# Constant rows of an attention operand filled by ScalarE, router logits shifted in PSUM, and a new word order in a fused attention and mixture-of-experts kernel

## The chip, the cores and the metric

The kernel runs on one core of one Trainium2 chip. The metric is the device time of one execution in microseconds (us). Engines go by the profile's names: PE is TensorE's matmuls, PEld its weight loads, DVE is VectorE, ACT is ScalarE, POOL is GpSimd, SP is SyncE, which here only issues transfers. A letter q behind an engine (SPq, ACTq) means its issuing of DMAs.

## The reference, cut to what matters

The input x is 16 sequences of 512 tokens with 128 channels. The first half is attention with 16 heads of 8 channels, rotary positions and a causal mask; the second half is a mixture of experts.

```python
x = x + _layernorm(attn(_layernorm(x), Wq, bq, Wk, bk, Wv, bv, Wp, bp))
x = x + _layernorm(ffn(_layernorm(x), gate_w, gate_b, w1, b1, w3, b3, w2, b2, ...))
# in ffn:
logits = xf @ gate_w + gate_b
scores = softmax(logits)                    # 16 experts
top_vals, top_idx = top_k(scores, 2)
a = silu(xf @ w1[e] + b1[e]) * (xf @ w3[e] + b3[e]);  y = a @ w2[e] + b2[e], weighted by cw
z = silu(xf @ sw1 + sb1) * (xf @ sw3 + sb3) @ sw2 + sb2    # shared expert
```

## The kernel before, in words

A batch is one sequence: four tiles of 128 tokens. The kernel has two stages. The first takes the 16 batches through attention, the router, the placing of each token's row in a scratch sorted by expert, and the shared expert. The second (from about 850 us on) runs the experts block by block over the sorted rows and sums the tokens' results at the end. The change touches the first stage.

**Words.** The first stage is software-pipelined by a text. `ORDER` is a list of words, and every engine walks the same list (`body(i)` over `steps_at(i, B)`), doing for each word its own share and skipping words in which it has none. A word such as `s2.0` is a step: `s` is the kind, 2 the group, 0 the number within it. A number behind `@`, or else the table `OFFSET`, says which batch it works on, relative to iteration i. `START` stands in place of `ORDER` in the first iteration, `DRAIN` in the last, and `CLOSING` (`ORDER` with two words moved) in the last but one. The engines aren't in step with each other: they meet only in semaphores, and each keeps the order of the text on its own queue.

The words that the prediction speaks of:

- `X` transposes the normalised batch (PE), ACT copies it to `xnT`. `V` and `Q` are the projections. `Q`'s bias is added by DVE into `front`, `cos` (DVE) and `sin0` to `sin3` (POOL) and `R` (POOL) make the rotation, `T` transposes its result (PE, then ACT and DVE write `spread`), and SP stores it in `parts_scratch` and reads it back in the layout of the scores (`shuffle`).
- `p0` to `p23` are scores of the first pass, of which only the row maxima are wanted: PE makes a product, DVE reduces it (line 1320). `M0`, `M1` transpose the maxima of half the heads (PE, copied by ACT), `N0`, `N1` are DVE's share of that (line 1325), and SP then carries them by four DMAs (line 623) into `qk_rounded`, where the second pass reads them: `M0`/`N0` for the half whose second pass begins at `s0.0` of the next iteration, `M1`/`N1` for the half whose second pass begins at `s2.0` of the same iteration. `s2.0` waits on PE for these four transfers (semaphore `m_in`).
- `s0.0` to `s3.5` are scores of the second pass: PE, then the exponential on ACT (line 983), then POOL's causal mask (`mask`, line 890). `v0.0` to `v3.3` are the products with the values: four weights of 32 columns each, into four groups of 32 PSUM partitions. `heads` brings their result back.
- `Y`, `W`, `zstats`, `zrstd`, `Z`, `residual` finish the attention; `rstats`, `rrstd`, `rnormal` normalise for the router; `rX` transposes; `rL` makes the router's logits. `choose` is DVE's bias and shift of them (function `shifted_logits`), `rexp` ACT's exponential, `chosen` DVE's softmax and top 2. `K` and `place` rank the tokens, `d0` to `d7` are POOL's indirect DMAs into the sorted scratch.
- `U0` to `U2` are the shared expert's first products; ACT and DVE (`G`) work on them, POOL (`H`) multiplies; `D` is the second product, 12 matmuls in the text and 24 in the trace.

**The PSUM ring.** The kinds `V X Q Y W T p rX rL U s D` write their product to one of three buffers of two PSUM banks (`wide0`, `wide1`, `scores_ps`), in turn, by the order of the words. So a product waits until the product three places before it has been read. `wide_free` (line 389) says which semaphore tells of that: for a `p` its maximum, for an `s` its exponential, for `rL` the semaphore `r_biased`.

**The start.** Rows 32 to 63 and 96 to 127 of `qk_rounded` hold constants (a staircase that makes the causal mask part of a matmul). POOL makes the pattern `stairs`, ACT copies it to heads 0 of two of the operands (line 959), and then ACT issues eight DMAs (line 965) that spread it over the 8 head columns, both sides and both parities of the buffer. Behind these eight issues on ACT's queue stands its first copy for a batch (line 1044, word `X`). SP issues the weight loads meanwhile, and behind them the fill of `sorted_scratch` (line 610) and the load of the second batch (line 659).

## Time and profile before

| | us |
|---|---|
| median of three runs | 1214.84 |
| lowest and highest | 1207.82, 1225.01 |
| the profiled execution, its own time | 1210.9 |
| its span, first to last instruction | 1209.2 |

Mean granted TensorE clock over the span: 0.938 of full speed. The profiled execution is 3.9 us (0.3%) under the median, and the three runs lie 17 us apart. The stretches of the span: a start up to about 150 us, a steady part up to 700 us in which the batches repeat with one period, four shorter periods up to about 850 us, then the experts and the sum over tokens. In a timeline row the first number is the start in us from the span's start, the second the duration, a name `a<-b` means that a is written from b, and the square bracket tells the engine's idle time ahead of the instruction and what ended it.

### The profile page before, as it was taken

What the parts mean: (1) busy time and instruction counts of PE and PEld (TensorE: products, weight loads), DVE (VectorE), ACT (ScalarE), POOL (GpSimd) and SP (SyncE); (2) the same over time, 40 slices, a digit from 0 to 9 for tenths busy, and PEclk for the clock granted to TensorE, in tenths of its full rate; (3) what the DMA queues carried; (4) which work ended last, traced back from release to release, by engine and by line L of the source; (5) the groups of instructions that cost most, each with busy time, mean ns of one, the idle gap of its engine ahead of it and who ended that gap; (6) DMA issues with size and microseconds to landing.
All of it is one profiled execution on the core that took longest, in us unless ns stands there. A gap on an engine that the chain in (4) does not pass through costs nothing.

```text
span 1209.2 us, 25499 instructions
## 1 busy us (share of the span) xinstructions
PE 1057.0 (87%) x8100; PEld 666.4 (55%) x8100; DVE 847.9 (70%) x2201; ACT 665.2 (55%) x1235; POOL 797.9 (66%) x949
## 2 busy tenths in 40 slices
PE   3279999999999999999999999998778788878896
PEld 1255555655655555556556566554456566656642
DVE  2276798888888888888888878763555565555534
ACT  1004667676676676766766766776234444444424
POOL 3534478787797787877977957667545555555547
PEclk8555899999999999999999999999789999999998
DMA  9643325324243253242442432417333333333266
GB/s 172 144 113 104 79 64 139 101 71 131 65 125 116 61 148 100 72 130 65 125 118 59 141 110 65 112 56 171 115 84 112 107 118 107 111 114 107 88 219 204
DMA packets 108168, 134.33 MB, mean 111 GB/s; under 512 B 15445, under 2 KB 79174, under 8 KB 103942
## 3 DMA queue, kind: packets, MB, share of 16 engines
q1 hardware_dynamic: 97222, 110.47, 33.8%
q0 software_dynamic: 8704, 18.17, 4.3%
q10 hardware_dynamic: 2112, 4.06, 1.6%
q8 instruction: 68, 1.11, 0.4%
q14 instruction: 62, 0.51, 0.1%
HBM read 76.80 MB, written 49.69 MB: 105 GB/s over the span
## 4 chain that ended last, share of the span: by engine, by line
PE 68%; DVE 12%; ACT 7%; issue 6%; POOL 2%; DMA 1%; SPq 0%; POOLq 0%; another core or an unknown queue 0%; ACTq 0%; DVEq 0%
PE wide L1664 12%; PE heads_ps L1521 10%; DVE mx L1320 6%; PE wide L1512 4%; PE scores_ps L1490 4%; PE wide L1549 4%; PE scores_ps L1512 3%; ACT values L983 3%; PE wide L1501 2%; PE scores_ps L1638 2%; PE wide L1553 2%; PE wide L1647 2%; PE wide L1585 2%; DVE lg L1149 2%; PE wide L1648 2%
## 5 line engine op out<-in xcount | busy, mean ns | idle before, releaser
L1320 DVE TENSOR_REDUCE mx<-wide 128x2 f32<-128x1024 f32 (+3 forms) x276 | 289.6, 1059 | 55.2 <-PE wide L1553 52.5
L983 ACT ACTIVATE values<-wide 128x1024 f32<-128x1024 f32 (+2 forms) x247 | 216.7, 881 | 77.3 <-PE wide L1512 72.1
L930 POOL DMA_INDIRECT token_scratch<-spread,e_id x144 | 138.2, 960 | 129.8 <-DVE spread L1360 69.6
L890 POOL TENSOR_SCALAR_AFFINE_SELECT values<-values 128x512 f32<-128x512 f32 x256 | 163.2, 647 | 82.8 <-ACT values L983 79.4
L1521 PE MATMUL heads_ps<-values 128*32 128x512 f32 (+3 forms) x2048 | 191.8, 459 | 1.2 <-POOL values L890 1.2
L879 POOL DMA_INDIRECT sorted_scratch<-zr,places x128 | 142.1, 1110 | 43.4 <-issue 27.6
L983 ACT ACTIVATE values<-scores_ps 128x1024 f32<-128x1024 f32 (+2 forms) x137 | 120.5, 880 | 60.7 <-PE scores_ps L1512 57.4
L1664 PE MATMUL wide<-qk,xnT 128*128 x288 | 114.4, 479 | 38.3 <-ACT xnT L1056 37.3
L1320 DVE TENSOR_REDUCE mx<-scores_ps 128x2 f32<-128x768 f32 (+3 forms) x108 | 107.9, 999 | 18.6 <-PE scores_ps L1553 16.9
L1512 PE MATMUL wide<-qk_rounded 34*128 34x384 f32 (+3 forms) x654 | 115.0, 391 | 4.5 <-DVE mx L1320 3.7
L900 POOL TENSOR_TENSOR front<-front,sin_sb 128x256 f32<-128x256 f32 x64 | 47.8, 760 | 103.0 <-DVE front L1299 103.0
L1549 PE MATMUL wide<-qk_rounded 34*128 34x128 f32 (+2 forms) x570 | 97.4, 348 | 9.6 <-ACT values L983 5.2
L1512 PEld LDWEIGHTS wide<-qk_rounded 34*128 34x128 f32 x654 | 57.4, 192 | 84.5 <-issue 33.9
L1553 PE MATMUL wide<-qk_rounded 60*128 60x128 f32 x754 | 88.7, 260 | 0.6
L1360 DVE TENSOR_SCALAR spread<-wide,e_w 128x128 f32<-128x128 f32 x144 | 49.9, 346 | 53.8 <-PE wide L1648 53.1
L1385 DVE SCALAR_TENSOR_TENSOR s_h<-s_th,wide 128x176 f32<-128x176 f32 x144 | 48.7, 338 | 48.5 <-ACT s_th L1073 28.6
L1490 PE MATMUL scores_ps<-hT,sw_sb 128*128 128x512 f32 (+1 forms) x140 | 70.6, 627 | 11.4 <-DVE mx L1320 9.9
L1549 PEld LDWEIGHTS wide<-qk_rounded 34*128 34x128 f32 x570 | 55.6, 192 | 45.2 <-issue 15.7
L1553 PEld LDWEIGHTS wide<-qk_rounded 60*128 60x128 f32 x754 | 71.7, 197 | 10.1 <-DVE mx L1320 5.0
L1073 ACT ACTIVATE s_th<-wide 128x176 f32<-128x176 f32 x144 | 45.5, 316 | 46.5 <-PE wide L1664 30.7
L1664 PEld LDWEIGHTS wide<-qk,xnT 128*128 128x128 f32 x288 | 44.2, 193 | 48.4 <-issue 48.2
L1521 PEld LDWEIGHTS heads_ps<-values 128*32 128x32 f32 x2048 | 43.6, 110 | 45.9 <-issue 26.0
(232 smaller groups left out, 2224.9 us busy)
## 6 DMA issues: line engine op xcount, KB each, us to landing
qk_rounded<-parts_scratch SPq DMA_DIRECT2D x256, 128.0 KB
parts_scratch<-spread SPq DMA_DIRECT2D x16, 1024.0 KB
qk<-sorted_scratch SPq DMA_DIRECT2D x144, 66.5 KB
front<-token_scratch SPq DMA_DIRECT2D x16, 512.0 KB, 4.8
xt<-attn_x SPq DMA_DIRECT2D x16, 256.0 KB
xr<-attn_x SPq DMA_DIRECT2D x16, 256.0 KB
x_scratch<-z SPq DMA_DIRECT2D x16, 256.0 KB
shared_scratch<-s_out SPq DMA_DIRECT2D x16, 256.0 KB
```

The source lines that it names most:

```text
L879: nc.gpsimd.indirect_dma_start(out=sorted_d[:, :], out_offset=bass.IndirectOffsetOnAxis(ap=places[e][:, n:n + 1], axis=0), in_=zr[e][:, n ...
L890: nc.gpsimd.affine_select(out=prob[n][:, :, 0:P], in_=prob[n][:, :, 0:P], compare_op=ALU.is_ge, fill=0.0, base=0, pattern=[[0, HG], [1, P] ...
L930: nc.gpsimd.indirect_dma_start(out=token_d[:, :], out_offset=bass.IndirectOffsetOnAxis(ap=e_id[j][:, k:k + 1], axis=0), in_=e_y[j][:, k, : ...
L983: nc.scalar.activation(free_ap(prob[kb][:, of_[0], :], [[2 * N, 2], [1, N * len(of_)]]), free_ap(unit[:, 0, :], [[512, 2], [1, N * len(of_ ...
L1320: nc.vector.tensor_reduce(free_ap(mx[:, c // 4 * 8 + c % 4, j:j + 1], [[NH // 4 * NT, 2], [NT, len(of_)]]), free_ap(unit[:, 0, :], [[512, ...
L1360: nc.vector.tensor_scalar(e_y[j][:, k, :], wide[n % 2][:, 1, 0:P], e_w[j][:, k:k + 1], None, ALU.mult).then_inc(e_ready, 1)
L1490: nc.tensor.matmul(unit[0:m, part, :], w[:, at:at + m], hT[:], start=True, stop=True).then_inc(done, 1)
L1512: last = nc.tensor.matmul(unit[:, side, k * N:(k + 1) * N], k_r[e][rows, c, kb * P:(kb + 1) * P], q_r[e][rows, c, kb * P:T], start=True, s ...
L1521: last = nc.tensor.matmul(heads_ps[32 * h4:32 * h4 + 32, n * P:T], vext[e][:, n, h4 // 2 * (NH // 2) + 2 * g + h4 % 2, :], prob[n][:, h4, ...
L1549: nc.tensor.matmul(unit[:, side, k * L:k * L + j * P], q_r[e][rows, c, j * P:L], k_r[e][rows, c, 0:j * P], start=True, stop=True)
L1553: last = nc.tensor.matmul(unit[:, side, k * L + j * P:(k + 1) * L], q_r[e][rows, c, j * P:L], k_r[e][rows, c, j * P:L], start=True, stop=True)
L1664: nc.tensor.matmul(wide[k % 2][:, 0, 0:2 * INTER], e_xT[k % 2][:], w13_sb[:, of[BG + k], :], start=True, stop=True).then_inc(e_up, 1)
```

## The change

It has four parts.

1. **Constant rows.** ACT fills all 8 head columns of the constant rows of the first two operands itself (two instructions of 32 partitions by 4096 elements in place of two of 64 by 512). Six DMAs of 32 rows by 4096 elements are left of the eight. Two are issued ahead of ACT's first `X` copy, and four behind it.
2. **Logits in PSUM.** `shifted_logits` adds the bias in place in PSUM and takes the maximum and the difference from there; only the difference is written to SBUF. The buffer of `rL` is released by `r_shifted`, two instructions later than by `r_biased`.
3. **Quarters.** A function `product` issues a product of 128 weight columns as four of 32 when its step is marked. `quarter_bridges` marks the words `V`, `Q`, `W` and `rL` where no more than four of them, and no other product, stand between two words `v` or `M`.
4. **A new order** in `ORDER`. `START` and `DRAIN` are as before.

```diff
+BRIDGES = ("V", "Q", "W", "rL")
+OTHER_PRODUCTS = ("s", "p", "K", "U", "D", "X", "T", "Y", "rX", "heads")
+LONGEST = 4
+def quarter_bridges(steps):
+    between = None
+    for step in steps:
+        if step.what in ("v", "M"):
+            for word in between or ():
+                word.quartered = len(between) <= LONGEST
+            between = []
+        elif step.what in OTHER_PRODUCTS:
+            between = None
+        elif step.what in BRIDGES and between is not None:
+            between.append(step)
+    return steps
...
-    "p16 R@4 U0@-1 G0@-1 D mask2.0@1 Q@4 H1@-1 s3.5 rrstd@0 p17 "
+    "chosen s3.5 p16 Q@4 G0@-1 U0@-1 H1@-1 D p17 rrstd@0 "
...
-                           rX=r_xT_ready, rL=r_biased, D=s_out_ready)
+                           rX=r_xT_ready, rL=r_shifted, D=s_out_ready)
...
             for n in range(2):
-                nc.scalar.activation(qkr[0:HALF_ROWS, n, 0, :], free_ap(stairs[:, n, :], [[0, NT], [1, P]]), ACT.Copy).then_inc(stairs_set, 1)
+                nc.scalar.activation(free_ap(qkr[ROWS:HALF_ROWS, n, 0, :], [[P, NH // 2 * NT], [1, P]]),
+                                     free_ap(stairs[ROWS:HALF_ROWS, n, :], [[0, NH // 2 * NT], [1, P]]), ACT.Copy).then_inc(stairs_set, 1)
+            def constant_rows(e, side):
+                for n in range(2):
+                    act.dma_start(words[side * HALF_ROWS + ROWS:(side + 1) * HALF_ROWS, 2 * e + n, :, :],
+                                  words[ROWS:HALF_ROWS, n, :, :]).then_inc(rows_filled, 16)
             act.wait_ge(stairs_set, 2)
...
+            constant_rows(0, 1)
...
                         nc.scalar.activation(xnT[b % 3][:], unit[:, 0, :], ACT.Copy).then_inc(xnT_ready, 1)
+                        if b == 0:
+                            constant_rows(1, 0)
+                            constant_rows(1, 1)
...
-                nc.vector.tensor_tensor(lg[:], unit[:, 0, 0:NT * E].rearrange("p (t e) -> p t e", t=NT),
-                                             over_tiles(gb_bc[:], 0, [[1, E]]), ALU.add).then_inc(r_biased, 1)
+                logits = unit[:, 0, 0:NT * E].rearrange("p (t e) -> p t e", t=NT)
+                nc.vector.tensor_tensor(logits, logits, over_tiles(gb_bc[:], 0, [[1, E]]), ALU.add).then_inc(r_biased, 1)
                 dve.wait_ge(r_biased, b + 1)
-                link(nc.vector.tensor_reduce(lmax[:], lg[:], axis=AX.X, op=ALU.max))
-                nc.vector.tensor_tensor(lg[:], lg[:], over_tiles(lmax[:], 1, [[0, E]]), ALU.subtract).then_inc(r_shifted, 1)
+                link(nc.vector.tensor_reduce(lmax[:], logits, axis=AX.X, op=ALU.max))
+                nc.vector.tensor_tensor(lg[:], logits, over_tiles(lmax[:], 1, [[0, E]]), ALU.subtract).then_inc(r_shifted, 1)
...
+            def product(step, out, weights, moving, start=True, stop=True):
+                width = QUARTER if step.quartered else P
+                for at in range(0, P, width):
+                    last = nc.tensor.matmul(out[at:at + width], weights[:, at:at + width], moving, start=start, stop=stop)
+                return last
```

SP's first shuffle waits for `stairs_set` too, beside the six transfers.

Three places show how the instructions move. The first is DVE's row at the router's logits, late in an iteration (`lg` the shifted logits, `lmax` their maximum, `mparts` the word `N0`, the `mx` row ahead of `esum` the word `p15`). Before:

```order
L1320 TENSOR_REDUCE mx<-wide 128x2 x2
L1145 TENSOR_TENSOR lg<-scores_ps,gb_bc 128x64
L1148 TENSOR_REDUCE lmax<-lg 128x4
L1149 TENSOR_TENSOR lg<-lg,lmax 128x64
L1325 SCALAR_TENSOR_TENSOR mparts<-misc,mparts 32x128
L1320 TENSOR_REDUCE mx<-scores_ps 128x2
L1153 TENSOR_REDUCE esum<-ex 128x4
```

Now:

```order
L1350 TENSOR_REDUCE mx<-wide 128x2 x2
L1355 SCALAR_TENSOR_TENSOR mparts<-misc,mparts 32x128
L1176 TENSOR_TENSOR scores_ps<-scores_ps,gb_bc 128x64
L1178 TENSOR_REDUCE lmax<-scores_ps 128x4
L1179 TENSOR_TENSOR lg<-scores_ps,lmax 128x64
L1350 TENSOR_REDUCE mx<-scores_ps 128x2
L1183 TENSOR_REDUCE esum<-ex 128x4
```

`N0` moved ahead of the three instructions on the logits, and those now read and write `scores_ps`.

The second place is DVE's row around the word `N1`, in the first half of an iteration (`st2` and `mv2` are `zstats`, `s_h0` is `G1`, `front,cos_sb` is `cos`). Before:

```order
L1306 TENSOR_TENSOR front<-front,cos_sb 128x1024
L1320 TENSOR_REDUCE mx<-wide1 128x2
L1325 SCALAR_TENSOR_TENSOR mparts1<-misc,mparts1 32x128
L1125 BN_STATS st2<-z 128x6 x4
L1129 BN_AGGR mv2<-st2 128x2 x4
L1320 TENSOR_REDUCE mx<-wide1 128x2
L1258 SCALAR_TENSOR_TENSOR s_h0<-s_th0,scores_ps 128x512
L1320 TENSOR_REDUCE mx<-wide0 128x2
```

Now:

```order
L1336 TENSOR_TENSOR front<-front,cos_sb 128x1024
L1350 TENSOR_REDUCE mx<-wide1 128x2
L1155 BN_STATS st2<-z 128x6 x4
L1159 BN_AGGR mv2<-st2 128x2 x4
L1350 TENSOR_REDUCE mx<-wide1 128x2
L1288 SCALAR_TENSOR_TENSOR s_h0<-s_th0,scores_ps 128x512
L1350 TENSOR_REDUCE mx<-wide1 128x2
L1355 SCALAR_TENSOR_TENSOR mparts1<-misc,mparts1 32x128
```

`N1` moved from behind the maximum of `p0` to behind that of `p2`: past `zstats`, the maximum of `p1`, `G1` and the maximum of `p2`.

The third place is PE's row at the end of an iteration (`values` 32x128 and 32x512 are `v2.3` and `v3.0`, `sw_sb` `U0`, `s_aT` `D`, `wqkv` `Q`, `qk_rounded` an `s` or a `p`). Before:

```order
L1521 MATMUL heads_ps<-values 32x512 x4
L1512 MATMUL wide<-qk_rounded 128x256 x4
L1549 MATMUL wide<-qk_rounded 128x128 x2
L1553 MATMUL wide<-qk_rounded 128x128 x2
L1549 MATMUL wide<-qk_rounded 128x128 x2
L1553 MATMUL wide<-qk_rounded 128x128 x2
L1490 MATMUL scores_ps<-hT,sw_sb 128x512 x2
L1501 MATMUL wide<-sw_sb,s_aT 128x128 x12
L1585 MATMUL wide<-wqkv,xnT 128x256 x4
L1512 MATMUL scores_ps<-qk_rounded 128x128 x4
```

Now:

```order
L1558 MATMUL heads_ps<-values 32x512 x4
L1549 MATMUL wide<-qk_rounded 128x128 x4
L1586 MATMUL scores_ps<-qk_rounded 128x128 x2
L1590 MATMUL scores_ps<-qk_rounded 128x128 x2
L1586 MATMUL scores_ps<-qk_rounded 128x128 x2
L1590 MATMUL scores_ps<-qk_rounded 128x128 x2
L1475 MATMUL wide<-wqkv,xnT 128x256 x4
L1527 MATMUL wide<-hT,sw_sb 128x512 x2
L1538 MATMUL scores_ps<-sw_sb,s_aT 128x128 x12
L1590 MATMUL wide<-qk_rounded 128x128 x4
```

`Q` moved ahead of `U0` and `D`, and `s3.5` ahead of `p16`. `Q` stands as one instruction per tile and half of 256 columns with 128 weight columns, as before.

## Rows read from the trace of the kernel before

**Rows 1.** Chain of waits, 200 to 330 us, two of its longest pieces: start, us
```profile
270.94 2.68 PE wide L1501 x24
319.10 2.68 PE wide L1501 x24
```
**Rows 2.** Windows of 100 us: length, then each engine's busy us, clock, DMA share, GB/s
```profile
400.00:500.00 100.00, 95.19 (x849) 58.60 (x848) 85.25 (x186) 67.21 (x95) 79.28 (x98) 0.98 0.36 103
700.00:800.00 100.00, 98.04 (x894) 59.64 (x891) 79.18 (x183) 68.96 (x99) 66.11 (x82) 0.97 0.36 94
```
**Rows 3.** Waits of PE, 200 to 700 us: us in total, times, longest
```profile
PE scores_ps L1490 <- DVE mx L1320: 9.9, 10, 1.0
PE scores_ps L1559 <- DVE mx L1320: 4.2, 11, 0.4
```
**Rows 4.** Timeline of ACT at the start
```profile
6.28 1.15 ACT L959 ACTIVATE qk_rounded<-stairs 64x512 fp32r<-64x512 f32 x2 [4.20 <-POOL stairs L806]
7.46 16.18 ACTq L965 DMA_DIRECT2D qk_rounded<-qk_rounded  x8
23.68 0.60 ACT L1044 ACTIVATE xnT<-wide 128x512 f32<-128x512 f32 x1 [16.25 <-issue]
...
37.77 1.02 ACT L1048 ACTIVATE spread<-wide 128x1024 fp32r<-128x1024 f32 x1 [8.30 <-PE wide L1592]
```
**Rows 5.** Timeline of SP and of DVE, second batch's load and statistics
```profile
29.11 4.04 SPq L659 DMA_DIRECT2D xt<-attn_x  x1
...
39.68 0.87 DVE L1125 BATCH_NORM_STATS2 st<-xt 128x6 f32<-128x128 f32 x4 [9.31 <-DMA xt<-attn_x]
...
40.99 1.19 DVE L1312 TENSOR_TENSOR spread<-wide,spread 128x1024 fp32r<-128x1024 f32 x1
```
**Rows 6.** Timeline of DVE at one batch's logits
```profile
313.08 0.23 DVE L1145 TENSOR_TENSOR lg<-scores_ps,gb_bc 128x64 f32<-128x64 f32 x1 [0.26 <-PE scores_ps L1566]
...
313.60 2.40 DVE L1149 TENSOR_TENSOR lg<-lg,lmax 128x64 f32<-128x64 f32 x1
...
316.13 0.94 DVE L1320 TENSOR_REDUCE mx<-scores_ps 128x2 f32<-128x768 f32 x1
...
317.43 0.65 DVE L1155 TENSOR_TENSOR scores<-ex,esum 128x64 f32<-128x64 f32 x1
```
**Rows 7.** Timeline of POOL beside it
```profile
314.04 1.29 POOL L868 TENSOR_TENSOR s_aT<-s_h,s_g 96x512 f32<-96x512 f32 x1
315.28 0.64 POOL L890 TENSOR_SCALAR_AFFINE_SELECT values<-values 128x512 f32<-128x512 f32 x1
```
**Rows 8.** Lines 1149 and 1155 over the span: ns min/median/max
```profile
L1149 DVE TENSOR_TENSOR lg<-lg,lmax x16: 226/2412/2425, 172.9 to 858.6; 128x64 f32<-128x64 f32 x16
...
L1155 DVE TENSOR_TENSOR scores<-ex,esum x16: 224/654/657, 174.8 to 859.6; 128x64 f32<-128x64 f32 x16
```
**Rows 9.** Timeline of PE, three value products and s2.0
```profile
277.50 0.64 PE L1521 MATMUL heads_ps<-values 128*32 128x256 f32 x8
...
278.50 0.43 PE L1521 MATMUL heads_ps<-values 128*32 128x128 f32 x8
...
296.46 0.50 PE L1512 MATMUL scores_ps<-qk_rounded 34*128 34x512 f32 x2 [0.28 <-DVE mx L1320]
...
298.52 0.86 PE L1521 MATMUL heads_ps<-values 128*32 128x256 f32 x16
```
**Rows 10.** Timeline of DVE around N1, and of SP's four transfers behind N0
```profile
288.58 0.27 DVE L1325 SCALAR_TENSOR_TENSOR mparts<-misc,mparts 32x128 fp32r<-32x128 f32 x1
...
291.80 0.69 DVE L1258 SCALAR_TENSOR_TENSOR s_h<-s_th,scores_ps 128x512 f32<-128x512 f32 x1 [0.53 <-ACT scores_ps L1011]
292.40 0.95 DVE L1320 TENSOR_REDUCE mx<-wide 128x2 f32<-128x768 f32 x1
...
316.22 2.47 SPq L623 DMA_DIRECT2D qk_rounded<-mparts  x4
```
**Rows 11.** DMA queues, 315 to 323 us in 40 slices of 0.2 us: busy tenths
```profile
DMA  0000000000001811000020154100000000000000
```

More of the change, by code:

```diff
@@ L79 @@
 NSET = NG // PAIR
+QUARTER = 32
 WIDTH = HS + 1
@@ L350, in program @@
         N_STAIR = 2 * STAIR + 1
-        N_ROWS = 8 * 16
+        N_ROWS = 6 * 16
         N_W = 10 * 16
```

30 lines of the change are left out of this document (12 added, 18 removed), and 12 rows, old and new, of the table ORDER.

## The prediction

> **What bounds the kernel now.** I read the windows first, then the waits of PE, then the timelines of single batches, and last the start. In the steady part the kernel repeats: the 24 matmuls of `D` come every 48.16 us (319.10 less 270.94) [rows 1]. Of 100 us there PE is busy for 95.2, DVE for 85.3, POOL for 79.3 and ACT for 67.2; in the later batches, where the front of the pipeline has run dry, PE is busy for 98.0 [rows 2]. So PE bounds the steady part. Its queue keeps the order of the text, and what a change of order can win is its idle time: 4.8 us in 100, or 2.3 us in a period of 48.16. Over the twelve long periods that is 28 us, 2.3% of the whole, a ceiling for all that only removes waits.
>
> The waits of PE say where the idle time lies. The largest is 9.9 us in 10 times, 0.99 a period, at line 1490, the word `U0`, ended by a DVE maximum; then 4.2 us in 11 times, 0.38 each, at line 1559, the word `rX` [rows 3]. `U0` waits for the maximum of `p15` through the ring, and DVE came to that maximum at 316.13 because the instruction two places ahead of it, the shift of the logits (line 1149), started at 313.60 and took 2.40 us for 64 elements a partition [rows 6]. The same instruction took 226 ns at its shortest and 2412 in the median [rows 8]. During it POOL ran two instructions back to back, 314.04 to 315.33 and 315.28 to 315.92, and it ended when the second did [rows 7]. So VectorE was kept out by POOL for about 2.2 us in each batch.
>
> At the start something else bounds: ACT fills in 1.15 us, then issues eight transfers from 7.46 to 23.64, 16.18 us in all, and only then copies the first batch's `xnT` at 23.68, idle for 16.25 us by "issue" [rows 4]. All later work of the first batch hangs on that copy.
>
> **Part by part.** The sums are made against the profiled execution's own time, 1210.9 us (span 1209.2 and 1.7 around it). It is 0.3% under the median of the runs shown, 1214.84, which themselves lie within 1207.82 and 1225.01.
>
> *Constant rows.* Going from 512 to 1024 elements costs ACT 0.42 us (1.02 less 0.60) [rows 4], 0.82 ns an element. So 4096 elements take 0.60 + 3584 x 0.00082 = 3.5 us, the two 7.1, and they end at 13.4. Upper bound: eight times the 1.15 of the two short ones, 9.2 us, end at 15.5. Two issues follow. One took 2.02 us on average in the full queue (16.18 / 8) and SP's small ones take 0.62 in an idle one (2.47 / 4) [rows 4, 10]; I take 0.7, since at that time nothing of ACT's is queued ahead. The copy then starts at 14.9, 8.8 us earlier; by the upper bounds at 19.5, 4.1 earlier. Four issues now stand between this copy and `V`'s, at most 8.1 us; `T`'s copy came 14.1 us after the first one (37.77 less 23.68) [rows 4], so they are hidden.
>
> A second chain meets this one: DVE wrote its part of `spread` at 40.99, though ACT had ended at 38.79, because the statistics of the second batch stand ahead of it and its tokens came only at 39.68 [rows 5]. That load stood at 29.11 to 33.15 on SP, behind the constants' traffic. Two of eight transfers are gone, which is 4.0 us of issue; if the load gains nothing but that, DVE's write moves by 4.0, and if it comes early enough, by 8.8 + 2.2 = 11.0. I take 8.0, with 4 and 11 as ends.
>
> The Trainium skill, "DMA: Bandwidth & Descriptors", section on queues, rings and completion order, says that each engine takes the queues in turn, packet by packet. The rows of the constants are now eight times as long, so by that rule SP's many small packets would each wait behind a long one, and the second batch's load would come no earlier than the constants' end; the gain would be near the lower end, 4. No row of the kernel before has such long packets.
>
> *Logits in PSUM.* The add took 0.23 us, and line 1149 now has one SBUF input. I put it at 0.23 like its own shortest (226 ns) [rows 8] and like the add, which has a PSUM and an SBUF input [rows 6]; the other end is 2.40, as before. DVE's maximum of `p15` then comes about 2.2 us earlier (with `N0` ahead of it now, at about 314.2), and `U0`, which `Q` now precedes too, waits for nothing: -0.99. What is late next is `p15` itself: its buffer is the one of `rL`, released now by the shift and no longer by the add, with `N0`'s 0.27 ahead of both. I put the release 0.4 later than PE comes: +0.4, with 0 and +0.7 as ends.
>
> The Trainium skill, "SBUF — State Buffer", section "Who interferes with whom", says that a DVE instruction with two SBUF inputs contends with a GpSimd instruction that reads SBUF, and one with a single SBUF input does not. The block at 313.60 agrees. It also says that the loser waits for one instruction; the rows show it waiting for two. By either reading line 1155, which keeps two SBUF inputs, remains exposed.
>
> *Order, the gains.* `v3.2 v3.3` and `v0.2 v0.3` now stand side by side, as `v1.2 v1.3` did. Two apart take 0.64 and 0.43, the pair 0.86 [rows 9]; less the overlap of neighbours of about 0.07 that is 0.14 saved for each: -0.28. `M0` moves into the place where `rX` waits and fills half of its 0.38: -0.2. Of the idle time not named so far I let half go: -0.3.
>
> *Order, the loss.* `N1` moves from behind the maximum of `p0` to behind that of `p2`. It started at 288.58; the maximum of `p2` started at 292.40 and took 0.95 [rows 10], so it now starts at 293.3, 4.7 us later. The chain ahead can't shrink, since `G1` at 291.80 waited for ACT's share of `U1` [rows 10]. Behind `N1` stand four transfers: the first of the other half's was issued at 316.22 and showed packets from 317.4, and four issues took 2.47, so the last lands about 3.3 us after the first issue and 3.6 after the maxima's start; the last packets of all in that window, at 320.2, give 4.3 as upper bound [rows 10, 11]. So all have landed at 296.9. `s2.0` started at 296.46 after waiting 0.28 for DVE [rows 9]; without that wait and with the pair `v0.2 v0.3` PE comes to it at about 296.1. It now waits 0.8 for the transfers: +0.8 in place of 0.28. What is queued behind it on PE is everything; SP's shuffle behind the four transfers has a whole iteration of slack.
>
> *Quarters.* In the new text every `V`, `Q`, `W` and `rL` has an `s`, `p`, `X` or `U` between it and a neighbouring `v`, so no word is marked, and `Q` still has 128 weight columns in PE's row. This part does nothing: 0.
>
> *Sum.* A period: -0.99 - 0.28 (`s2.0`'s wait for DVE) - 0.28 - 0.2 - 0.3 + 0.4 + 0.8 = -0.85; twelve of them, -10.2. In the four short periods PE has little idle to lose and the wait of `s2.0` stays: +0.3 each, +1.2. Steady -9, start -8: 1210.9 - 17 = 1194. The experts' part has the same instructions and only starts earlier. This is 1.4% less; a measurement of this kernel can tell about 2% from no change.
>
> **Rivals.**
> - *The waits vanish.* If the transfers land before PE comes and the release of `rL` is hidden, a period wins 0.85 + 0.8 + 0.4 = 2.05, close to the ceiling of 2.3: -24.6, short periods -1, start -8: 1177. For it: my +0.8 is a small difference of large numbers. Against it: the chain `U1`, `G1`, `p2`, `N1` is rigid. Chance 0.27.
> - *The block moves.* Line 1155 has two SBUF inputs and was blocked already for 0.43 us (654 ns against 224) [rows 8]. If it falls where POOL runs on, `chosen` takes up to 2.2 us more, the maximum of `p16` comes late, and `D`, which now waits for it through the ring, stalls PE by about 1 us: +12. Then 1206. Against it: POOL's order is shifted too. Chance 0.17.
> - *The start gives only 4*, by the long rows. Then 1198. Chance 0.06.
> - *`N1` turns the balance: slower.* `s2.0` pays the whole lateness of `N1`. The gain of 17 us is eaten when its wait reaches 0.8 + 17 / 16 = 1.9 us instead of 0.8. Transfers that take 1.2 us each instead of 0.62, between the idle queue's and the full queue's 2.02, would make it 3.1: +2.3 in 16 periods, +37, so 1231. For it: SP's queue issues other work all the time. Against it: near 296 the queue is idle. Chance 0.08.
> - *It doesn't do what it says.* For the quarters that is so already and in the sum.
>
> **How the numbers follow.** The forecast, 1194 with its own range 1187 to 1201, has 0.42. Under 1187 (2% less) lie the first rival and a little of the forecast: 0.34. Over 1235 lies less than half of the last: 0.04. The rest is within 2%: 0.62. For 8 in 10 the range leaves out the last rival and half of the first: 1176 to 1214.
>
> **What would show it.** Right: the copy of `xnT` at 14 to 16 us; line 1179 at 0.23 us; no wait of PE for a maximum at `U0`; a wait of 0.5 to 1.1 us at `s2.0` ended by a DMA; a period of 47.1 to 47.6. Wrong: a period under 46.6 (no wait at `s2.0`), or over 48; line 1185 at 2 us with a stall at `D`; the second batch's statistics later than 36 us.

## The result and the profile after

| us | before | after |
|---|---|---|
| median, ten runs each | 1214.29 | 1250.94 |
| lowest and highest | 1207.82, 1225.01 | 1234.82, 1263.58 |
| the profiled execution, its own time | 1210.9 | 1252.58 |
| its span | 1209.2 | 1250.8 |
| mean granted TensorE clock of the span | 0.938 | 0.898 |

The ratio after to before is 1.025, 95% interval 1.0192 to 1.0308. The change made the kernel slower by 2.5%, where 1.4% faster was forecast, and 1250.94 lies far outside the range given. Medians here are over all runs of a kernel; ratios and their intervals are the record's, for runs counted as fast (within 1.5% of the kernel's fastest), against the kernel before in the same session.

The windows of the kernel after come first, those of the prediction's two stretches and then three stages:

```profile
400.00:500.00 100.00, 95.94 (x848) 59.47 (x840) 81.29 (x178) 65.71 (x94) 78.58 (x94) 0.95 0.36 101
700.00:800.00 100.00, 95.10 (x803) 57.06 (x803) 71.92 (x156) 64.14 (x91) 65.66 (x81) 0.90 0.31 84
90.00:250.00 160.00, 155.52 (x1096) 93.81 (x1098) 106.74 (x215) 83.19 (x114) 88.13 (x110) 0.70 0.28 77
250.00:700.00 450.00, 430.44 (x3806) 267.92 (x3803) 367.31 (x805) 298.08 (x423) 356.33 (x427) 0.96 0.36 103
```

And two of these stages in the kernel before:

```profile
90.00:250.00 160.00, 152.16 (x1306) 90.59 (x1306) 128.91 (x250) 99.98 (x136) 103.00 (x130) 0.89 0.35 97
250.00:700.00 450.00, 428.13 (x3856) 262.83 (x3858) 384.30 (x816) 304.54 (x432) 362.35 (x439) 1.00 0.36 101
```

The column to read is the clock, behind POOL's: 0.70 where it was 0.89, 0.96 where it was 1.00. PE's busy share hardly moved (95.94 of 100 against 95.19 in [rows 2]), and DVE's fell from 85.25 to 81.29, for the most part by the change itself: the two shifts of the logits in 100 us no longer stand blocked for 2.2 us each. A busy share says nothing of how fast the busy engine goes. Between 90 and 250 us PE is "busier" than before and gets through 1096 matmuls instead of 1306.

The chain of waits of the kernel after shows `D` in three neighbouring iterations:

```profile
296.30 2.68 PE scores_ps L1538 x24
...
343.39 2.68 PE scores_ps L1538 x24
...
395.10 2.68 PE scores_ps L1538 x24
```

The first period is 47.09 us long, as forecast (47.1 to 47.6; before 48.16 [rows 1]). The second is 51.71 long. So there are two sorts of period, and the timeline of PE shows the difference at `s2.0`, once in each:

```profile
365.23 0.23 PE L1590 MATMUL wide<-qk_rounded 60*128 60x128 f32 x2
366.80 0.80 PE L1549 MATMUL scores_ps<-qk_rounded 34*128 34x512 f32 x2 [1.34 <-DMA qk_rounded<-mparts]
...
418.49 0.50 PE L1549 MATMUL scores_ps<-qk_rounded 34*128 34x512 f32 x2 [1.33 <-DMA qk_rounded<-mparts]
```

Both times PE stood still for 1.3 us, for the transfers behind `N1`. At 418.49 the two matmuls take 0.50 us, at 366.80 0.80: the clock had fallen to its lower level. One window shows how long that lasted:

```profile
366.70:376.90 10.20, 10.11 (x49) 4.99 (x50) 5.17 (x13) 4.91 (x7) 8.08 (x10) 0.50 0.54 136
376.90:465.60 88.70, 84.72 (x779) 53.85 (x778) 75.06 (x165) 59.84 (x86) 70.68 (x85) 1.00 0.33 96
```

At 366.7 the granted clock is 0.50 (1.2 GHz) for 10.2 us, then 1.00 (2.4 GHz) until 465.6, where it falls behind the next but one pause. A stretch of 10.24 us at the lower level makes a period 4.61 us longer, 0.45 us for each microsecond. The whole span has 256.1 us at the lower level, against 151.0 before; 105.1 more, times 0.45, is 47 us. The profiled execution is 41.7 us longer. So, by an estimate that takes the 0.45 of this one pair of periods for the whole span, the clock takes more than the whole loss, and what the change does to the instructions gains about 5.

Where the 41.7 us lie can be read from the words `D` of both kernels: 22.6 ahead of the first, 7.7 in the nine long periods behind it, 11.4 in the last six, nothing behind the last. At 2.4 GHz the nine periods would have been 10.7 us shorter than before (9 times 47.09, 423.8 us, against 434.5); they took 442.2, so the low stretches, with two longer waits of 1.9 and 2.0 us at `s2.0`, cost 18.4 there.

The waits of PE from 200 to 700 us:

```profile
PE scores_ps L1549 <- DMA qk_rounded<-mparts: 14.6, 10, 2.0
PE misc L1498 <- DVE y L1147: 2.4, 11, 0.2
PE scores_ps L1596 <- DVE mx L1350: 1.6, 9, 0.2
```

`U0`'s wait [rows 3] is gone and `rX`'s is less than half. `s2.0` waits 1.46 us on average. DVE and SP ahead of it:

```profile
362.63 0.27 DVE L1355 SCALAR_TENSOR_TENSOR mparts<-misc,mparts 32x128 fp32r<-32x128 f32 x1
```

```profile
362.93 2.47 SPq L646 DMA_DIRECT2D qk_rounded<-mparts  x4
```

`N1` starts at 362.63, four issues take 2.47 us as in [rows 10], and the last transfer lands at 366.80, 4.17 us after `N1`'s start.

The router's logits on DVE:

```profile
L1179 DVE TENSOR_TENSOR lg<-scores_ps,lmax x13: 224/225/225, 238.7 to 830.8; 128x64 f32<-128x64 f32 x13
...
L1185 DVE TENSOR_TENSOR scores<-ex,esum x16: 224/225/740, 186.4 to 902.8; 128x64 f32<-128x64 f32 x16
```

The shift takes 225 ns where it took 2412, and the instruction of `chosen` has not taken the block over: its median fell from 654 [rows 8] to 225 ns.

The start on ACT:

```profile
6.25 7.12 ACT L983 ACTIVATE qk_rounded<-stairs 32x4096 fp32r<-32x4096 f32 x2 [4.17 <-POOL stairs L830]
13.40 1.97 ACTq L989 DMA_DIRECT2D qk_rounded<-qk_rounded  x2
15.42 0.60 ACT L1071 ACTIVATE xnT<-wide 128x512 f32<-128x512 f32 x1 [2.05 <-issue]
15.44 9.22 ACTq L989 DMA_DIRECT2D qk_rounded<-qk_rounded  x4
...
29.83 1.02 ACT L1078 ACTIVATE spread<-wide 128x1024 fp32r<-128x1024 f32 x1 [4.38 <-PE wide L1627]
```

And on SP, then DVE:

```profile
13.61 1.91 SPq L682 DMA_DIRECT2D xt<-attn_x  x1
```

```profile
36.53 0.87 DVE L1155 BATCH_NORM_STATS2 st<-xt 128x6 f32<-128x128 f32 x4 [14.10 <-DMA xt<-attn_x]
...
37.84 1.19 DVE L1342 TENSOR_TENSOR spread<-wide,spread 128x1024 fp32r<-128x1024 f32 x1
```

The copy of `xnT` came at 15.42, 8.3 us earlier, and ACT's part of `spread` 7.9 us earlier. The second batch's tokens were issued 15.5 us earlier than in [rows 5], at 13.61, and still came only at 36.53, 3.2 us earlier. DVE waited for them with its own part of `spread` behind, and so this chain gained 3.2 us.

### The profile page after: what moved, and what is told of

It reads as the page before. It is cut to its first block, busy times and chain, and to the rows that moved or that the text cites. A ratio compares the mean times of both kernels' runs of the same rounds, so it can differ in the third digit from the quotient of the medians.

```text
span 1250.8 us, 25496 instructions
## 1 busy us (share of the span) xinstructions
PE 1099.2 (88%) x8100; PEld 694.6 (56%) x8100; DVE 835.3 (67%) x2201; ACT 671.6 (54%) x1235; POOL 801.0 (64%) x949
## 3 DMA queue, kind: packets, MB, share of 16 engines
q10 hardware_dynamic: 288, 3.15, 1.2%
## 4 chain that ended last, share of the span: by engine, by line
PE 68%; DVE 10%; DMA 6%; issue 5%; ACT 5%; SPq 4%; POOL 2%; another core or an unknown queue 1%; POOLq 0%; DVEq 0%; ACTq 0%
PE heads_ps L1558 11%; PE wide L1699 10%; DVE mx L1350 5%; PE wide L1475 5%; PE scores_ps L1527 5%; PE wide L1549 5%; PE wide L1586 3%; PE scores_ps L1549 3%; PE scores_ps L1673 2%; PE scores_ps L1538 2%; DMA qk_rounded<-mparts 2%; PE wide L1682 2%; PE wide L1527 2%; SPq L646 2%; PE wide L1683 2%
## 5 line engine op out<-in xcount | busy, mean ns | idle before, releaser
L1350 DVE TENSOR_REDUCE mx<-wide 128x2 f32<-128x1024 f32 (+3 forms) x281 | 285.9, 1036 | 97.2 <-PE wide L1590 84.2
L1010 ACT ACTIVATE values<-wide 128x1024 f32<-128x1024 f32 (+2 forms) x241 | 209.8, 874 | 107.0 <-PE wide L1549 101.4
L1558 PE MATMUL heads_ps<-values 128*32 128x512 f32 (+3 forms) x2048 | 200.9, 493 | 0.0
L903 POOL DMA_INDIRECT sorted_scratch<-zr,places x128 | 134.7, 1052 | 68.4 <-DVE places L1284 43.1
L1010 ACT ACTIVATE values<-scores_ps 128x1024 f32<-128x1024 f32 (+2 forms) x143 | 127.8, 893 | 76.5 <-PE scores_ps L1549 72.5
L1699 PE MATMUL wide<-qk,xnT 128*128 x288 | 115.6, 484 | 36.2 <-ACT xnT L1086 34.6
L1549 PE MATMUL wide<-qk_rounded 34*128 34x384 f32 (+3 forms) x646 | 120.4, 414 | 5.1 <-DMA qk_rounded<-mparts 3.6
L1586 PE MATMUL wide<-qk_rounded 34*128 34x384 f32 (+2 forms) x538 | 96.5, 361 | 8.6 <-DVE mx L1350 6.5
L1549 PE MATMUL scores_ps<-qk_rounded 34*128 34x512 f32 (+3 forms) x378 | 68.3, 397 | 19.6 <-DMA qk_rounded<-mparts 18.2
L1390 DVE TENSOR_SCALAR spread<-wide,e_w 128x128 f32<-128x128 f32 x144 | 49.9, 346 | 51.8 <-PE wide L1683 48.8
L924 POOL TENSOR_TENSOR front<-front,sin_sb 128x256 f32<-128x256 f32 x64 | 58.7, 927 | 37.9 <-DVE front L1329 37.7
L1415 DVE SCALAR_TENSOR_TENSOR s_h<-s_th,wide 128x176 f32<-128x176 f32 x144 | 48.6, 337 | 49.8 <-ACT s_th L1103 24.1
L1558 PEld LDWEIGHTS heads_ps<-values 128*32 128x32 f32 x2048 | 49.7, 116 | 39.7 <-issue 18.3
```

The source lines that it names most:

```text
L903: nc.gpsimd.indirect_dma_start(out=sorted_d[:, :], out_offset=bass.IndirectOffsetOnAxis(ap=places[e][:, n:n + 1], axis=0), in_=zr[e][:, n ...
L1010: nc.scalar.activation(free_ap(prob[kb][:, of_[0], :], [[2 * N, 2], [1, N * len(of_)]]), free_ap(unit[:, 0, :], [[512, 2], [1, N * len(of_ ...
L1350: nc.vector.tensor_reduce(free_ap(mx[:, c // 4 * 8 + c % 4, j:j + 1], [[NH // 4 * NT, 2], [NT, len(of_)]]), free_ap(unit[:, 0, :], [[512, ...
L1549: last = nc.tensor.matmul(unit[:, side, k * N:(k + 1) * N], k_r[e][rows, c, kb * P:(kb + 1) * P], q_r[e][rows, c, kb * P:T], start=True, s ...
L1558: last = nc.tensor.matmul(heads_ps[32 * h4:32 * h4 + 32, n * P:T], vext[e][:, n, h4 // 2 * (NH // 2) + 2 * g + h4 % 2, :], prob[n][:, h4, ...
L1586: nc.tensor.matmul(unit[:, side, k * L:k * L + j * P], q_r[e][rows, c, j * P:L], k_r[e][rows, c, 0:j * P], start=True, stop=True)
```

## The experiments

The theory after the first reading: PE's pause at `s2.0` lets the granted clock fall, and the fall, not the pause, takes the time. The rivals: the wait by itself; something else in the new order; the start. In the diffs a word list is shortened to what is moved. Added products work on constants, go into PSUM that nobody reads, and do no work of the kernel. The table puts all runs together; the low stretches and the words `D` are those of each kernel's profiled execution, the medians are over all its runs. The kernel before was measured again in each session, with medians of 1209.6 (e1 to e4), 1213.1 (e5 to e8), 1213.7 (e9 to e12) and 1207.9 (e13, e14); the kernel after was measured in the first session alone. So kernels of different sessions are best compared by their ratios.

| | median us | ratio to before, 95% | first `D` at | last `D` at | us at 1.2 GHz, 90-250 | 250-700 |
|---|---|---|---|---|---|---|
| before | 1214.3 | | 222.7 | 875.9 | 34 | 3 |
| after | 1250.9 | 1.025 (1.019-1.031) | 245.3 | 917.6 | 96 | 38 |
| e1 `N1` early | 1209.1 | 1.001 (0.995-1.008) | 220.1 | 863.5 | 41 | 21 |
| e2 `N1` late alone | 1274.7 | 1.057 (1.046-1.068) | 221.8 | 945.0 | 51 | 75 |
| e3 six products | 1199.0 | 0.994 (0.989-0.998) | 220.1 | 865.2 | 32 | 7 |
| e4 old order | 1236.2 | 1.024 (1.013-1.034) | 217.0 | 894.8 | 38 | 92 |
| e5 start alone | 1208.6 | 1.000 (0.995-1.005) | 238.0 | 888.3 | 85 | 3 |
| e6 logits alone | 1236.0 | runs 1199.9-1255.8 | 239.4 | 924.7 | 85 | 92 |
| e7 old order, filled | 1209.5 | 0.993 (0.987-0.999) | 225.2 | 874.2 | 48 | 0 |
| e8 three products | 1208.7 | 0.990 (0.976-1.003) | 238.6 | 900.0 | 72 | 27 |
| e9 order alone | 1226.7 | 1.016 (1.000-1.032) | 227.5 | 897.3 | 41 | 51 |
| e10 six behind | 1233.6 | 1.025 (1.010-1.039) | 221.2 | 903.8 | 30 | 24 |
| e11 early, fill at `rL` | 1198.4 | 0.989 (0.975-1.004) | 239.2 | 870.5 | 86 | 0 |
| e12 early, fill at `s2.0` | 1190.9 | 0.988 (0.975-1.000) | 219.9 | 857.6 | 32 | 0 |
| e13 early, pause by DVE | 1222.9 | 1.014 (1.008-1.019) | 225.2 | 895.6 | 46 | 41 |
| e14, the kernel of e12 | 1193.4 | 0.990 (0.984-0.995) | 218.2 | 860.0 | 31 | 14 |

**e1: `N1` early.** The kernel after with two words moved.

```diff
-s1.0 W mask3.0 p0 zstats H2 s1.1 v0.1 M1@0 s1.2 p1 ... p2 N1@0 v0.2
+s1.0 W mask3.0 p0 M1@0 N1@0 zstats H2 s1.1 v0.1 s1.2 p1 ... p2 v0.2
```

> The changed kernel, with M1 and N1 alone moved back to stand behind p0, as before. Theory (clock): PE's pause at s2.0 for N1's transfers, 1.46 us in each of ten periods, lets the granted clock fall; without it no low stretch follows there, every period is 47.1 us or less, the mean granted clock is 0.93 or more, and the time is 1190 to 1205. Rival 1 (the wait alone): only the waits go, 14.6 us in ten periods, so 1230 to 1238 with the clock still at about 0.90. Rival 2 (the rest of the new order): M1 and N1 do not matter, the time stays at 1245 to 1255.

1209.08 us, ratio 1.0013 (0.995 to 1.0076), against 1.025 with `N1` late. The pause at `s2.0` is gone, the nine steady periods are 46.63 to 46.83 us but for two of 49.8, and no low stretch stands at `s2.0` any more. It is 4 us above what the theory gave: the mean clock was 0.903 to 0.931 over the ten runs, and low stretches have come up at another place, behind the router's logits (448, 592 and 687 us). The rival of the bare wait asked for 1230 or more and falls; so does the rest of the new order. What the place of `M1` and `N1` costs is about 2.4%. The wait itself is little of it: at 2.4 GHz a period is 47.09 us with it and 46.80 without, 3.5 us over twelve periods.

**e2: `N1` late, alone.** The kernel before with the same two words moved the other way.

```diff
-W p0 M1@0 mask2.2 N1@0 normal zstats s1.1 mask2.3 v0.1 s1.2 ... d3 v0.2 p2 s1.3
+W p0 mask2.2 normal zstats s1.1 mask2.3 v0.1 M1@0 s1.2 ... d3 v0.2 p2 N1@0 s1.3
```

> The kernel before, with M1 moved behind v0.1 and N1 behind p2, and nothing else. Theory (clock): the pause at s2.0 appears, 1 to 1.5 us ended by a DMA, low clock follows it in about half of the periods, and the time is 1235 to 1255. Rival 1 (the wait alone): 1225 to 1232 with the clock at 0.93 to 0.94. Rival 2 (the rest of the new order): 1212 to 1218.

1274.69 us, ratio 1.0569, the slowest of all. Two words later in the text, and nothing else: its periods are 52.1 and 53.8 us in turn, every one with a low stretch, 75 us of them between 250 and 700. PE's wait for the transfers is 1.25 us. Sixteen such waits would be 20 us; the loss is 65. This is beyond the theory's own range (1255).

**e3: six products ahead of the wait.**

```diff
+                            if g:
+                                pe.wait_ge(m_ready[1], b + 1)
+                                for _ in range(6):
+                                    nc.tensor.matmul(misc[:], onesb[:], free_ap(onesb[:], [[0, NT], [1, P]]), start=True, stop=True)
                             pe.wait_ge(m_in[g // (NG // 2)], N_MAXIMA * (b + 1))
```

> The changed kernel, with six products of 512 columns issued on PE into the free buffer misc as soon as N1 has left it and ahead of the wait of s2.0: they do no work of the kernel, and fill the pause with about 1.3 us of matmuls. The transfers come as late as before. Theory (clock): PE is as late at s2.0 as in the changed kernel, but is not idle, so no low stretch follows: mean granted clock 0.92 or more, 1215 to 1230. Rival 1 (the wait alone): 1250 or more, since the wait stays and filler is added. Rival 2 (the rest of the new order): 1250 to 1260, low stretches at other places.

1198.99 us, ratio 0.9938 (0.9892 to 0.9984): 2.5% slower has become 0.6% faster, by giving PE more to do. One batch in PE's timeline:

```profile
336.99 1.47 PE L1548 MATMUL misc<-onesb 128*128 128x512 bf16 x6
338.39 0.50 PE L1553 MATMUL scores_ps<-qk_rounded 34*128 34x512 f32 x2
```

`s2.0` starts right behind the six. `N1` is as late as in the kernel after, and a period is 47.16 to 47.48 us with one exception (48.74, in which `s2.0` waited 1.4 us after all). The lateness of the transfers and the rest of the order are out: both are in this kernel unchanged. It also beat the theory's range (1215 to 1230), which had been set too cautiously.

**e8: three of them.** `range(3)` in place of `range(6)`.

> The changed kernel with three products of 512 columns ahead of the wait of s2.0 in place of six, so that about half of the pause, 0.6 to 0.8 us, stays. Theory (clock): a shorter pause lets the clock fall less often; periods of 47.1 with one to four low stretches between 250 and 700 us (the changed kernel has five there, the one with six products one), 1200 to 1225. Rival (any pause there, however short, brings the fall): 1240 or more.

Four runs from 1194.6 to 1224.3, median 1208.7. (The expectation names five low stretches of the kernel after between 250 and 700 us; it has four.) Half of the pause stays, and the profiled execution, the slowest of the four, has three low stretches there, two of them right behind its two longest pauses (1.08 and 1.19 us) and one elsewhere. Between the two other doses, then, and with a spread that shows that the same kernel can fall or not.

**e10: the six products behind `s2.0`.** The control: the same addition, with the pause left.

> Control to the run with six products ahead of s2.0's wait: the same six products, but issued behind s2.0's own, so that PE's pause stays and 1.3 us of matmuls are added to a period. Theory (the pause lets the clock fall): low stretches stay near s2.0, 1245 to 1265. Rival (any six more products per period keep the clock up, wherever they stand): no low stretches, period 47.1 + 1.3 = 48.4, 1212 to 1222.

```profile
344.43 0.50 PE L1549 MATMUL scores_ps<-qk_rounded 34*128 34x512 f32 x2 [1.34 <-DMA qk_rounded<-mparts]
344.86 2.21 PE L1555 MATMUL misc<-onesb 128*128 128x512 bf16 x6
346.99 0.69 PE L1590 MATMUL wide<-qk_rounded 34*128 34x384 f32 x2
```

1233.59 us, ratio 1.0247, as slow as the kernel after. The pause is 1.34 us as there, the clock falls a microsecond behind it (the six take 2.21 us here, 1.47 in e3), and it does so at 246, 345, 444, 547 and 646 us, every other batch (and at 465 us elsewhere). So the additional work alone doesn't keep the clock up behind the pause; in e3 its place in the pause did. The time doesn't show this as well as the stretches do. Behind the pause the six products are paid for in full: a period at 2.4 GHz is 48.67 us, 1.5 longer than e3's, which over twelve to sixteen periods is 18 to 24 of the 34.6 us between the medians of e10 and e3. And the mean clock of e10, 0.923 to 0.931, is well above the kernel after's, 0.890 to 0.915. The expected 1245 was too much: with six large products right behind the pause the low stretches there are a third as long as behind the pause of the kernel after.

**e13: the pause without the transfers.** `N1` early, and PE waits at `s2.0` for a maximum it doesn't need.

```diff
+                            if g and exists(i, 1):
+                                pe.wait_ge(p1_max, (b + 1) * P1_N + 7)
                             pe.wait_ge(m_in[g // (NG // 2)], N_MAXIMA * (b + 1))
```

> N1 early, and at s2.0 PE also waits for the maximum of p6, the product just ahead of it, which it does not need. So the pause stands at the same place, 1.0 to 2.0 us, but no transfer is late, and nothing else of the kernel is. Theory (it is the pause of PE there that lets the clock fall, whatever ends it): periods of 47.5 to 48.5 at high clock, low stretches right behind s2.0 in several periods, mean clock 0.92 or less and 1225 to 1255. Rival (late transfers, or N1's place, bring the falls in another way): only the pause's own length is paid, 16 times 0.8 to 1.2 us on the run with N1 early, and low stretches stay behind the logits' products: 1215 to 1225 with a clock of 0.92 or more.

```profile
441.26 0.23 PE L1592 MATMUL wide<-qk_rounded 60*128 60x128 f32 x2
443.16 0.79 PE L1551 MATMUL scores_ps<-qk_rounded 34*128 34x512 f32 x2 [1.67 <-issue]
```

```profile
443.00:453.00 10.00, 9.84 (x47) 4.72 (x48) 4.77 (x13) 4.69 (x6) 7.87 (x9) 0.50 0.52 134
```

The profile can't name this wait ("issue"), but shows its 1.67 us. 1222.85 us, ratio 1.0137. Periods of 47.3 to 47.5 and of 51.8 to 51.9 stand side by side, and the low stretches begin right at `s2.0` (296, 443, 542, 689 us): the picture of the kernel after, with all transfers in time. The time itself is under the theory's 1225 and within the rival's range; what decides is where the low stretches are, and the mean clock of 0.915 or 0.916 in all four runs, under the 0.92 that parted the two. In the profiled execution it is 30 us faster than the kernel after, of which 20 lie ahead of the first `D`.

**e4: the old order in the kernel after.** `ORDER` as before; constant rows and logits stay.

> The changed kernel with the word order of the kernel before: constant rows and logits in PSUM stay. Theory (clock, caused by the order): 1195 to 1207, that is 3 to 4 us less by the start and up to 12 by the logits, with the clock at 0.93 or more and no longer block at line 1179. Rival (the start moves the phase of the first batches so that the clock stays low up to 190 us): 1220 or more, with the first D at 240 us or later instead of 219.

1236.2 us, ratio 1.0237. Both theories missed. The first `D` is at 217.0, 5.7 us earlier than before, so the start isn't to blame; but seven of the periods that follow are slow, five of them 54.5 us long. There is no pause over 0.4 us in them. (The expectations of e6 and e7 speak of seven falls, and e6's of 17 us in each: five were of 17.1 us, two of 3.4.)

**e5 and e6: the two parts alone, in the kernel before.** Constant rows in e5, logits in e6.

> The kernel before with the constant rows alone (part 1 of the change). Theory (clock): the start gives 3 to 5 us and the rest depends on where the low stretches fall; the first D comes at 218 to 220 us and the time is 1205 to 1215 if the clock stays at 0.93 or more. Rival (constant rows turn the first batches slow): first D at 235 us or later, 1225 or more.

> The kernel before with the logits in PSUM alone (part 2). At high clock a period is 47.1 us, 1.0 less than before's 48.1, since U0's wait goes. Theory (clock): if the shorter period brings the low stretches of the run with the old order (17 us in each of seven periods), it is this part that brings them: 1225 to 1240, periods of 54.5. Rival (the start brings them, or both together): 1200 to 1206, clock 0.935 or more.

The start alone: 1208.56 us, ratio 1.0003 (0.9952 to 1.0054), nothing that can be measured; its steady periods are 48.1 as before. Its first `D` at 238 us is the rival's, its time is not: the profiled execution was the slowest of ten, with 85 us at 1.2 GHz between 90 and 250.

The logits alone: 1236.0 in the median of four runs, from 1199.9 (mean clock 0.936) to 1255.8 (0.888); they lie too far apart for a ratio on record. Three of the four are slower than the slowest of before in that session (1223.8), the fourth is as fast as its fastest (1199.97). With e4, whose five runs were 1222.5 to 1237.6, and e5, which lost nothing, this points at the logits, without the certainty that e1 to e3 have for `N1`. The chain of its profiled execution, two neighbouring `D`:

```profile
294.03 2.68 PE wide L1501 x24
...
348.54 2.68 PE wide L1501 x24
```

Its timeline of PE and a window between them:

```profile
304.55 0.33 PE L1549 MATMUL wide<-qk_rounded 34*128 34x128 f32 x2 [0.34 <-ACT values L983]
```

```profile
304.00:322.00 18.00, 17.66 (x88) 9.06 (x86) 9.60 (x21) 8.94 (x13) 10.23 (x14) 0.53 0.52 159
```

54.51 us for a period that takes 47.14 where the clock holds (its sixth). With the 1 us wait of `U0` gone the kernel should have won 12 us, and no run shows that it does. In the profiled execution six of the ten batches between 250 and 720 us have a low stretch of 17 us, two one of 3.4 and two none, and all eight begin within 0.9 us behind one and the same place: behind `heads1`, in a row of products of 34 rows with a pause of 0.34 us. The kernel before makes the same products with the same pause there, nine times between 250 and 700, and its clock falls behind one of them, for 3.4 us:

```profile
425.93 0.33 PE L1549 MATMUL wide<-qk_rounded 34*128 34x128 f32 x2 [0.34 <-ACT values L983]
```

```profile
426.80:430.10 3.30, 3.30 (x29) 2.04 (x26) 2.88 (x6) 1.62 (x2) 3.07 (x5) 0.50 0.79 235
```

So the place was weak already in the kernel before, where it made the one period of 49.38 us. That the pause there is what lets the clock fall is not shown.

**e7: four products behind `heads1`.** e4 with an addition ahead of that place.

```diff
                         last.then_inc(heads_transposed, 1)
+                        if g:
+                            kept_busy(4)
```

> Constant rows and logits in PSUM with the old order, and four products of 512 columns into heads_ps behind each heads1, about 0.86 us of matmuls that do no work of the kernel, ahead of the place after which the clock fell in seven periods. Theory (clock falls after a pause in a stretch of small products, and stays up if PE is given more there): no fall at that place, periods of 47.9 to 48.1, mean clock 0.93 or more, 1205 to 1218. Rival (the falls come from the length of the period or from the chip, not from what PE does there): falls stay, 1240 to 1250.

```profile
321.33 2.68 PE wide L1538 x24
...
369.33 2.68 PE wide L1538 x24
```

1209.51 us, ratio 0.9931 (0.9868 to 0.9993), 27 us under e4. No low stretch between 139 and 852 us, every long period 48.0. The rival's times didn't come. But the products changed two things: what PE does in that stretch, and the period, from 47.14 to 48.00, near the 48.1 of the kernel before. A short period alone doesn't bring falls (e3 has 47.2 and e12 47.0, without a fall from 250 to 680 us), but with the old order the two weren't tried apart. The pause there is 0.50 us in e7, longer than in e4, and no fall follows it.

**e9: the new order alone,** in the kernel before.

> The kernel before with the new word order alone: logits through SBUF, eight transfers of constant rows. Theory (clock, caused by the pause at s2.0): the pause of 1 to 1.5 us for N1's transfers is there and low stretches follow it, so the time is 1235 to 1255. Rival (the start and the logits in PSUM are needed as well for the falls): 1205 to 1218.

1226.7 us, ratio 1.0161 (1.0004 to 1.0319). Low stretches of 10 us follow the pause in every other batch (251, 350, 449, 548, 647 us), periods are 47.1 and 51.7. The order needs neither of the other parts for this. The time is under the theory's 1235; of the 22.7 us between the profiled executions of e9 and the kernel after 17.8 lie ahead of the first `D`, which stands at 227.5, not 245.

**e11 and e12: `N1` early and products elsewhere.** e11 puts two behind the router's logits, into the free bank of their buffer, e12 three ahead of `s2.0`, as e3 did.

> N1 early, and two products of 512 columns into the free bank of rL's buffer behind the logits' products (16 columns each), the stretch after which the clock fell at 448, 592 and 687 us in the run with N1 early. They do no work of the kernel. Theory: these falls go, a period of 46.75 + 0.4 = 47.2, 1193 to 1205. Rival (falls are not tied to that stretch): as many as before, 1208 to 1220.

> N1 early, and three products of 512 columns ahead of s2.0, where PE now has no pause to fill; they do no work of the kernel. A period of 46.75 + 0.65 = 47.4. Theory: the falls of the run with N1 early lie elsewhere, behind the logits' products, and stay: 1210 to 1222. Rival (more work anywhere keeps the clock up): 1195 to 1205.

e11: 1198.43 us, no low stretch from 210 to 835 us, periods of 46.68 to 46.89; the two products cost almost nothing. e12: 1190.93 us, the fastest, and there the theory failed: with three products ahead of `s2.0`, where PE now has no pause, the profiled execution has no low stretch between 250 and 700 us, behind the logits either. That of e14, the same kernel, has two, where e1 has three. That a product in one place prevents a fall in another is suggested by this and not shown.

**e14: e12 again, with more rounds.**

> The version with N1 early and three products ahead of s2.0 again, with more rounds, since it was the fastest: 1187 to 1197 and a ratio of 0.98 to 0.99 to the kernel before if its lead is real; 1200 or more if the four runs of the first time were luck of the first batches' clock, which differs from run to run.

1193.37 us (1185.28 to 1201.18), ratio 0.9896 (0.9838 to 0.9954). It beats the kernel before by 1.0%, and the kernel after by 3.5% going by the two ratios (4.6% by the medians of different sessions).

## Why the prediction was wrong

**The step that failed** is the term "+0.8" of *Order, the loss*, and with it the sentence that a period's cost is its idle time. It was asked how long PE would stand still at `s2.0` and not what it would find afterwards. The size was off too, but little: `N1` to the last landing took 4.17 us instead of 3.6, under the upper bound 4.3, and PE was ready 2.8 us after `N1`'s start, as forecast (296.1 less 293.3; 366.80 less 1.34 less 362.63). That makes 1.34, in the mean 1.46, in place of 0.8. In twelve periods this is 8 us, and other terms made up for it: the periods at 2.4 GHz came out as forecast. What the term left at nothing is the clock. It falls behind the pause and takes 4.6 us in every period it hits, and with `M1` and `N1` back in their place 2.4% of the time is won back (e1). The prediction didn't mention the clock, though the trace before had 151 us at 1.2 GHz, and one period of 49.38 among those of 48.1, around a low stretch at 427 us.

**The rival that ended on the other side** named the right place, `s2.0` behind `N1`, and the wrong price. It put the point of decision at a wait of 1.9 us. The wait was 1.46, under it, and the kernel was slower. e2 and e3 show why a wait in microseconds was no measure: 1.25 us of wait cost 65 us in e2, and filling the pause took the ratio from 1.025 to 0.994 in e3, 3.1% or 38 us.

**The start, -8:** copy at 15.42 (forecast 14.9), fills 7.12 us (7.1); two issues 0.99 each (0.7). All within the bounds. The second chain came out at 3.2 us, under the lower end of 4. The Trainium skill, "DMA: Bandwidth & Descriptors", on queues, rings and completion order, had spoken against the change: the queues are served in turn, packet by packet, so many small packets wait behind long ones. The trace agrees as far as it goes: a load issued at 13.61 landed at 36.53, while ACT's queue carried 3.15 MB in 288 packets (before, 4.06 MB in 2112). It can't tell the turns from two other things: the fill of `sorted_scratch` stands ahead of the load on the same queue of SP, issued at 13.06, and the DMA engines were busy for 0.97 of the time from 13.6 to 36.5. That the load would be late belonged in the sum and not among the rivals with 0.06. Over the runs the start is worth nothing measurable (e5).

**Logits, -0.99:** right in mechanism and size, 225 ns for 2412 and `U0`'s wait gone; e6's period at 2.4 GHz is 47.14 against 48.1. The Trainium skill, "SBUF — State Buffer", "Who interferes with whom", is borne out: one SBUF input, no block. The release of `rL`'s buffer, +0.4, didn't come in the long periods: between 200 and 700 us PE shows no wait for line 1179, and only between 700 and 870 us three, of 1.1 us in all. That the block would move to line 1185 didn't happen. But the same part, alone, was slower in three runs of four (e6). The wait it removed did no work, and yet the kernel with it mostly held its clock.

**Order, the gains:** right. At 2.4 GHz a period is 47.09, the lower end of the forecast; with `N1` early 46.8 (e1), where "the waits vanish" had said 46.1. With the pause filled the profiled execution took 1193.24 us, where the forecast was 1194. That it comes so near is in part luck: of the 17.7 us it is under the profiled execution before, 6.9 lie behind the last `D`, where nothing was forecast, and only 2.6 ahead of the first, where 8 were. For the long periods the sum over instructions held, and it lacked the clock.

**Short periods, +0.3 each:** too little. Three of them were 48.7 to 49.8 us long (before 44.4 to 46.5), since with less between `N1` and `s2.0` the wait grows, to 7.1 us in four times between 700 and 870 us, and low stretches follow here too. The last six intervals between `D` together took 11.4 us more, where 1.2 were forecast.

**Quarters, 0:** no word is marked and PE has 8100 matmuls in both profiles. The part does nothing.

**What stays open.** What the clock goes by was shown only in part. A pause of 1.3 us at `s2.0` is followed by a fall in about every second batch and not in the others, though PE does the same work in both; in e6 falls stand behind a pause of 0.34 us that the kernel before has too, with one fall in nine; and the kernel before waits 0.99 us at `U0` in each of nine periods between 250 and 700 us, with no fall behind any of these. Nor is it settled why the first batches run at 1.2 GHz for 85 to 96 us in some profiled executions (after, e5, e6, e11) and for 30 to 50 in most others. About 22 of the kernel after's 41.7 us lie ahead of its first `D`, with 54.6 us more at 1.2 GHz there; e5, with the order of before, came to its first `D` 15.3 us later than the kernel before. How much of the 22 is the change's and how much the execution's wasn't tried.

The Trainium skill, "TensorE: Matmul & The Clock Gate", "HAM oscillation — how this bites in real kernels", describes a kernel whose clock falls in each wait for a DMA, and a cure, a loop order that keeps the engine supplied with products. Here, too, the clock falls after waits for a DMA, but behind about every second one, and behind a wait for DVE as well (e13); e3 keeps the engine busy by other means and the falls go. The Trainium skill, "TensorE: Matmul & The Clock Gate", "A second HAM failure mode: psum-queue depth-cycling", says that brief idling between groups of products was enough in another kernel. e6, with its 0.34 us, fits that and doesn't prove it.

## What to carry to other kernels

Where TensorE is the bound, read the granted clock beside its busy share, first in the kernel before: if periods of two lengths stand there, a change of order can make more or fewer of the long ones, and here that was worth more than the waits it removed. Price a new pause of TensorE not by its length alone but also by the low stretch behind it, which took 4.6 to 7.4 us of a batch here. Where a pause can't be removed, dummy products in it can pay: six of them, 1.5 us, took the ratio from 1.025 to 0.994; and whether a shorter period is a gain is known only once it has run several times.

## What the runs showed of the hardware

- Filling idle time with useless matmuls made a kernel 3% faster (ratio 1.025 to 0.994), while the same matmuls a microsecond later left the ratio at 1.025: they shortened the low stretches from 10 to 3.4 us and cost 1.5 us a period themselves.
- A pause of 1.67 us at the same place, ended by DVE and no transfer, was followed by low stretches of 10 us too (e13).
- With a wait of 1 us a batch removed, a kernel was slower in three runs of four (1230.7 to 1255.8 against a median of 1213.1), and in its trace the clock fell at another place of the batch; the fourth run took 1199.9.
- A low stretch often repeats at the same word of the program: five periods in a row of 54.46 to 54.52 us (e4), or every other one (after, e9, e10). The same kernel gave 1199.9 and 1255.8 us on one chip.
- The transfers behind `N1`: four issues on a free queue took 2.47 us as before, but from the last issue to the landing it was another 1.4 us.
